# Cross attention of a two-layer decoder: 32-row products in four row groups, replaced by 128-row products with block-diagonal queries

## The chip, the cores and the metric

One Trainium2 chip, one core of it. The metric is device time in microseconds (us) of one execution, the median of several runs. The kernel's engines are TensorE (PE in the profile, its weight loads PEld), VectorE (DVE), ScalarE (ACT), GpSimd (POOL) and SyncE (SP, which here only issues DMAs). The engines run side by side and meet at semaphores.

## The reference, cut to what matters

Eight batches of 100 query tokens and 361 context tokens, width 256. Two decoder layers, each with self attention, cross attention, a feed-forward part and a LayerNorm after each. The cross attention of layer 0 is

```
q = split_heads(query @ Wq.T + bq)        # 16 heads of 16
k = split_heads(key @ Wk.T + bk)
v = split_heads(value @ Wv.T + bv)
scores = einsum('bhqd,bhkd->bhqk', q, k) / sqrt(16)
scores = where(mask == 0, -1e9, scores)
out = einsum('bhqk,bhkd->bhqd', softmax(scores), v)
```

Layer 1 has the same without a mask, and an output matrix Wo behind it. All of it is float32. The kernel keeps that precision by splitting an operand into a high and a low part (names that end in H and L) and adding products of the parts.

## The kernel before, in words

The stages run in the order a0, x0, f0, a1, x1, f1; x0 and x1 are the two cross attentions, and the change lies in these. Both go through eight batches s, and each batch needs 16 heads times 3 chunks of keys (128, 128 and 105 context positions).

Keys of one batch lie in two tiles, `k2` and `k3`, of shape [128, 4, 362]: the 128 partitions are four quarters of 32 rows, one head in each quarter, and the 4 is the head group. In a quarter, `k2` holds the high and the low part of the key row by row, and `k3` the high part beside a row of ones. Queries lie in the same way in `q1` (the high part twice) and `q2` (the low part, and in the quarter's second row the negated maximum of each query's scores). So `k2`·`q1` + `k3`·`q2` is the score minus its maximum, and the exponential can read it at once.

The maximum comes first, from a product of its own. `maxima` (line 1590 and following; the product is line 1596) computes for one head the scores [100 queries x 362 keys] from 32 rows of `q1` and `k2` into PSUM bank 0 or 1, and VectorE takes the row maximum (line 1139; in x0 line 1136, which adds the mask's penalty on the way). 16 maxima of a batch are turned into rows by `max_rows` (line 1604), copied negated by ScalarE (`xmr`, line 754) and put into `q2` by one DMA (line 293).

`scores` (line 1632) makes, for one chunk, four banks of [keys x 400]: bank 2+j belongs to quarter j, and its 400 columns are 4 groups of 100 queries. Each product has 32 rows and 100 columns; products of the four quarters stand behind one another in the program. Per batch there are 3 chunks x 4 groups x 2 halves x 4 quarters = 96. In x0 the mask's penalty (`pens`, laid out by GpSimd in 32-row pieces, line 440) is added first by 16 products of 32 rows and 400 columns per chunk (line 1625) with a one-hot tile `turns`. ScalarE takes the exponential of the four banks in one instruction of 1600 columns (line 760), and `attend` (line 1647) multiplies the result with the values, 32 products per chunk.

The order on every engine is written out by hand. In TensorE's loop over s the maxima of batch s+1 stand between and inside the score blocks of batch s; `keys(s + 2, ...)` and `values(s + 2, ...)` (line 1429) project the context of the batch after next. A projected key half goes to ScalarE (`ksH`, line 660), VectorE (`ksL`, line 1039) and then by six DMAs (line 277) into `k2` and `k3`; the first maxima of batch s+2 open the next turn of the loop. In the program before, `attend(s, 1)` stands behind the second key half at the end of a turn. SyncE issues all DMAs from one queue, in order; each wait in it holds what is behind.

Of the kernel before, what the change touches and what calls it, by code (L numbers as in the profile page):

```python
# [9 lines left out]
B, S, D, S2 = 8, 100, 256, 361  # L10
T = B * S
P = 128
# [23 lines left out]
              a1=((0, 1536), (1536, 1536)), x1=((0, 1024), (1024, 1024), (2048, 1024)))  # L36
# [5 lines left out]
PW, TURN = 364, 25  # L42
# [16 lines left out]
def build(nc, xT, xtok_in, ctxT, mask, wa0, wx0, wa1, wx1, rw1, be2, we1, we2, wf1, cols_in, rows_in, out, LAYERS=6):  # L59
# [4 lines left out]
    with ctx:  # L64
# [18 lines left out]
        wraw = sb("wraw", [P, W_COLS // 2])  # L83
        bx, bq = sb("bx", [P, 4, KH]), sb("bq", [P, 2, KH])
# [26 lines left out]
        with ExitStack() as st:  # L111
            xa = dict(
                q1=[sb(f"q1_{n}", [P, G4, 2, S], R, st) for n in range(2)], q2=[sb(f"q2_{n}", [P, G4, 2, S], R, st) for n in range(2)],
                p=sb("xp", [P, 3, 4, G4, S], F32, st), qs=sb("qs", [P, KH, ST], F32, st), qst=[sb(f"qst{x}", [P, KH, ST], R, st) for x in "HL"],
                oT=sb("xoT", [P, ST * 2], F32, st), xb=sb("xb", [S, 2, D], F32, st), mx=sb("xmx", [S, 2, XH], R, st),
                mr=sb("xmr", [4, G4, S], R, st), rl=sb("xrl", [S, 2, XH], F32, st))
            with ExitStack() as st2:
                masked, later = sb("masked", [S, 2, S2], F32, st2), sb("pens_1", [P, 4, PW], R, st2)
                sb("pens_apart", [P, 142], F32, st2)
                xa.update(masked=masked, mrows=sb("mrows", [P, 4, PW], I32, st2), turns=sb("turns", [P, 4, S], R, st2),  # L120
                          pen=sb("pen", [S, 3, S2P], F32, st2), pens=[sb("pens_0", [P, 4, PW], R, st2), later])
            with ExitStack() as st2:
                xa.update(oH=sb("xoH", [P, 2, KH, S], R, st2), oL=sb("xoL", [P, 2, KH, S], R, st2), xo=sb("xo", [S, 2, D], F32, st2),
                          bo=sb("xbo", [S, D], F32, st2))
            sb("x_apart", [P, 6842], F32, st)
# [100 lines left out]
        def _(sp):  # L226
# [13 lines left out]
            for l in order:  # L240
# [10 lines left out]
                if l in ("a0", "a1") and order[-1] != l:  # L251
# [7 lines left out]
                    def masks(s):  # L259
                        if s >= 3:  # L260
                            sp.wait_ge(sem("x_mx"), 16 * (s - 2))
                        sp.dma_start(xa["pen"][:, s % 3], mask[0:S, s].bitcast(F32)).then_inc(sem(f"x_mraw{s % 3}"), 16)

                    def mask_rows(s):
                        sp.wait_ge(*((sem("x_pens"), s) if s else (sem("x_turns"), 1)))
                        for j in range(4):
                            sp.dma_start(xa["mrows"][32 * j:32 * j + TURN], mask[:, s, 0:PW].rearrange("(t i) k -> i t k", t=4)).then_inc(sem("x_mrows"), 16)

                    def keys(s):
                        sp.wait_ge(sem("x_kL"), 2 * s + 2)  # L270
                        if s < s0 + 3:
                            sp.wait_ge(sem("x_k3set"), 3 * int(x[1]) + s - s0 + 1)
                        else:
                            sp.wait_ge(sem("x_sp"), 3 * (s - 2))
# [4 lines left out]
                    def queries(j):  # L279
                        n = PAIRS * int(x[1]) + j  # L280
                        sp.wait_ge(sem("x_qL"), n + 1)
                        if j < 2:
                            sp.wait_ge(sem("x_q2set"), 2 * int(x[1]) + j + 1)
                        else:
                            sp.wait_ge(sem("x_sp"), 3 * (s0 + 2 * j - 2))
                        for to, i, half in (("q1", 0, 0), ("q1", 1, 0), ("q2", 0, 1)):
                            for e in range(2):
                                sp.dma_start(xa[to][j % 2][i::2, e::2].rearrange("p m b q -> p m (b q)").bitcast(F32),
                                             xa["qst"][half][64 * e:64 * e + 64].bitcast(F32)).then_inc(sem("x_" + to), 16)

                    def max_rows(s):
                        sp.wait_ge(sem("x_mr"), s + 1)
                        sp.dma_start(xa["q2"][s // 2 % 2][1::32, :, s % 2].bitcast(F32), xa["mr"][:].bitcast(F32)).then_inc(sem("x_m"), 16)
# [4 lines left out]
                    if x == "x0":  # L298
                        for s in range(3):
                            masks(s)  # L300
                        sp.wait_ge(sem("x_mzero"), 1)
                        for j in range(4):
                            sp.dma_start(xa["mrows"][32 * j:32 * j + TURN, :, 0:S].bitcast(F32),
                                         cols_in[0:S, COLS["ident"]:COLS["ident"] + S].rearrange("(t i) q -> i t q", t=4)).then_inc(sem("x_traw"), 16)
                        contexts(s0 + 1)
                        mask_rows(0)
                        keys(s0)
                        mask_rows(1)
                    else:
                        contexts(s0 + 1)  # L310
                if l in ("x0", "x1"):
                    if l == "x1":
                        keys(s0)
                    queries(0)
                    contexts(s0 + 2)
                    keys(s0 + 1)
                    queries(1)
                    max_rows(s0)
                    if l == "x0" and LAYERS > 3:
                        load_weights("a1", [0])  # L320
                    for s in range(s0, s0 + B):
                        t = s - s0
                        if l == "x0" and 1 < t + 1 < B:
                            mask_rows(s + 1)
# [1724 lines left out]
```

## Time and profile before

| | |
|---|---|
| median of 3 runs | 1148.82 us (1148.42 to 1158.46) |
| profiled execution | 1139.76 us |
| its span, first to last instruction | 1138.0 us |
| mean granted TensorE clock | 0.796 |
| PE busy | 908.5 us (80%), 7744 instructions |
| DVE / ACT / POOL busy | 589.1 / 332.8 / 373.3 us |
| chain that ended last, by engine | PE 59%, DVE 17%, issue 7%, ACT 5%, DMA 5%, POOL 3%, SPq 3% |

The profiled execution took 1139.76 us, of which 1138.0 us are the span; it is 9 us under the median of the runs. The granted clock is a share of full speed: TensorE runs at one of two levels, 2.4 GHz (1.0) or 1.2 GHz (0.5), and a value between is a mean over a stretch. The chain of waits is followed back from the last instruction, so its shares say which engine's work set the end. Idle time of an engine costs nothing where the chain runs elsewhere.

### The profile page before, as it was taken

The page shows a single profiled execution, that of the slowest core. Times are in us where ns is not written, and L with a number is a line of the kernel's source. Part 1 is how long each engine was busy: PE and PEld are TensorE (multiplying, and loading weights), DVE is VectorE, ACT ScalarE, POOL GpSimd, SP SyncE. Part 2 cuts the span into 40 slices and gives each one's busy share as a digit, 9 for nine tenths or more (in the row PEclk, how much of TensorE's full clock was granted, in tenths as well). Part 3 has the DMA queues.
Part 4 walks back from the last instruction along what each step waited for, and adds up shares of the span by engine and source line. Part 5 has one row for each costly group of instructions (what it writes and reads, how often), then busy time and mean ns, then how long its engine had stood idle before and what let it go on. Part 6 is the DMA issues. An engine that isn't in the chain of part 4 may idle for free.

```text
span 1138.0 us, 19322 instructions
## 1 busy us (share of the span) xinstructions
PE 908.5 (80%) x7744; PEld 798.3 (70%) x7744; DVE 589.1 (52%) x1131; ACT 332.8 (29%) x541; POOL 373.3 (33%) x219
## 2 busy tenths in 40 slices
PE   4997678886778697999956989876777887958994
PEld 4886467765666686999945868675565666758994
DVE  3765333434433153578667765654433444337886
ACT  2533123222222361543311121222223232312331
POOL 2624303235313231424034596942001020023441
PEclk9987666677665787999978999997677767568998
DMA  5202522233220211121010000015023222001210
GB/s 192 56 21 60 135 64 69 61 81 101 89 61 21 79 47 37 38 75 38 1 33 1 1 1 0 19 34 133 18 57 89 64 68 55 9 28 42 55 41 29
DMA packets 34804, 59.87 MB, mean 53 GB/s; under 512 B 5297, under 2 KB 27729, under 8 KB 33605
## 3 DMA queue, kind: packets, MB, share of 16 engines
q1 hardware_dynamic: 34186, 56.12, 17.2%
q10 hardware_dynamic: 542, 2.68, 0.7%
q8 instruction: 55, 0.90, 0.3%
q14 instruction: 21, 0.16, 0.0%
HBM read 35.16 MB, written 0.82 MB: 32 GB/s over the span
## 4 chain that ended last, share of the span: by engine, by line
PE 59%; DVE 17%; issue 7%; ACT 5%; DMA 5%; POOL 3%; SPq 3%; DVEq 0%; POOLq 0%; ACTq 0%
PE PB L1429 33%; PE PB L1632 5%; PE PB L1596 5%; PE PB L1647 4%; DMA k<-ksL 3%; PE PB L1874 3%; SPq L277 2%; PE PB L1625 2%; PE PB L1855 2%; ACT xp L760 2%; DVE xmx L1139 1%; DVE xn L954 1%; DVE kg L1309 1%; DVE ksL L1039 1%; PE PB L1655 1%
## 5 line engine op out<-in xcount | busy, mean ns | idle before, releaser
L1596 PE MATMUL PB<-k,q 32*100 32x362 f32 x256 | 97.2, 533 | 89.3 <-DMA k<-ksL 51.4
L1596 PEld LDWEIGHTS PB<-k,q 32*100 32x100 f32 x256 | 41.6, 216 | 121.8 <-DMA k<-ksL 54.1
L1136 DVE CUSTOM_DVE_ANT_0 masked<-PB,pen 100x361 f32<-100x361 f32 x128 | 64.7, 532 | 111.9 <-PE PB L1596 111.9
L760 ACT ACTIVATE xp<-PB 128x1600 f32<-128x1600 f32 (+1 forms) x48 | 71.8, 1497 | 161.3 <-PE PB L1632 161.3
L1139 DVE TENSOR_REDUCE xmx<-PB 100x1 fp32r<-100x361 f32 x128 | 63.8, 529 | 73.6 <-PE PB L1596 72.7
L1632 PE MATMUL PB<-q,k 32*128 32x100 f32 (+1 forms) x1536 | 91.6, 352 | 1.6 <-DMA q<-xmr 1.3
L1632 PEld LDWEIGHTS PB<-q,k 32*128 32x128 f32 (+1 forms) x1536 | 88.6, 274 | 3.6 <-issue 2.3
L1241 DVE TENSOR_TENSOR hL<-h,hH 128x400 fp32r<-128x400 f32 x64 | 63.3, 1003 | 22.9 <-ACT hH L840 22.9
L429 POOL TENSOR_TENSOR cL<-craw,cH 128x768 fp32r<-128x768 f32 x16 | 28.9, 1807 | 136.9 <-ACT cH L651 136.9
L556 POOL TENSOR_TENSOR vp<-a1v,rows 100x4096 f32<-100x4096 f32 x8 | 68.5, 8557 | 2.1 <-ACT a1v L869 2.1
L1647 PE MATMUL PB<-xp,xv 128*32 128x100 f32 (+1 forms) x1536 | 67.3, 345 | 0.1
L1429 PE MATMUL PB<-xH,slotH 128*128 128x256 f32 (+3 forms) x136 | 43.7, 321 | 26.1 <-DVE xL L1030 13.6
L1874 PE MATMUL PB<-a1pT,vp 100*128 100x100 f32 x512 | 59.0, 276 | 5.1 <-ACT a1pT L878 5.1
L1874 PEld LDWEIGHTS PB<-a1pT,vp 100*128 100x128 f32 x512 | 57.8, 192 | 6.6 <-issue 3.4
L440 POOL TENSOR_SCALAR pens<-mrows 128x1456 fp32r<-128x1456 int32 x8 | 41.0, 5120 | 63.3 <-DMA mrows<-mask_dram 63.1
L1647 PEld LDWEIGHTS PB<-xp,xv 128*32 128x32 f32 (+1 forms) x1536 | 51.9, 154 | 11.2 <-issue 9.1
L836 ACT ACTIVATE h<-PB,cols 128x400 f32<-128x400 f32 x64 | 38.6, 604 | 63.8 <-PE PB L1429 56.6
L400 POOL TENSOR_TENSOR rstd<-veps,mhalf 100x2 f32<-100x2 f32 x16 | 11.4, 714 | 117.4 <-DVE veps L949 117.1
L1855 PE MATMUL PB<-kg,qr 128*100 128x400 f32 x128 | 45.2, 507 | 5.9 <-DVE xL L998 3.0
L1429 PEld LDWEIGHTS PB<-xH,slotH 128*128 128x128 f32 (+1 forms) x136 | 29.0, 213 | 27.9 <-DVE xL L1030 13.6
L1039 DVE SCALAR_TENSOR_TENSOR ksL<-PB,bx,ksH 128x362 fp32r<-128x362 f32 x32 | 18.6, 587 | 56.2 <-ACT ksH L660 56.2
L1429 PE MATMUL PB<-hH,w2H 128*128 128x400 f32 x128 | 45.2, 353 | 1.8 <-ACT cwb L844 1.8
(287 smaller groups left out, 2518.0 us busy)
## 6 DMA issues: line engine op xcount, KB each, us to landing
k<-ksH SPq DMA_DIRECT2D x64, 181.0 KB, 3.1
f0raw<-we_dram SPq DMA_DIRECT2D x8, 1024.0 KB, 4.9
craw<-ctxT_dram SPq DMA_DIRECT2D x16, 384.0 KB, 4.0
k<-ksL SPq DMA_DIRECT2D x32, 181.0 KB, 3.2
f1raw<-wf_dram SPq DMA_DIRECT2D x12, 384.0 KB, 3.2
mrows<-mask_dram SPq DMA_DIRECT2D x32, 142.2 KB
q<-qstH SPq DMA_DIRECT2D x32, 100.0 KB, 2.6
wraw<-wx_dram SPq DMA_DIRECT2D x5, 512.0 KB, 3.7
```

The source lines that it names most:

```text
L440: nc.gpsimd.tensor_scalar(flat(xa["pens"][s % 2][:]), flat(xa["mrows"][:]), 0.0, -MASKED, ALU.is_equal, ALU.mult).then_inc(sem("x_pens"), 1)
L556: nc.gpsimd.tensor_tensor(a1["vp"][:, b].rearrange("p h (g d) -> p h g d", g=XH), a1["v"][:, b].rearrange("p (g d) -> p g d", g=XH).unsque ...
L760: nc.scalar.activation(xa["p"][0:CHUNK[c], c].rearrange("p j g q -> p j (g q)"), PB[0:CHUNK[c], 2:6, 0:2 * ST], ACT.Exp).then_inc(sem("x_e ...
L1136: ins = nc.vector.tensor_tensor_reduce(xa["masked"][:, h % 2], sc, xa["pen"][:, s % 3, 0:S2], 1.0, -3e38, ALU.add, ALU.max, at)
L1139: ins = nc.vector.tensor_reduce(at, sc, AX.X, ALU.max)
L1241: nc.vector.tensor_tensor(f0["hL"][:, m // 8 % 2, m % 8], f0["h"][:, m % 4], f0["hH"][:, m // 8 % 2, m % 8].bitcast(F32), ALU.subtract).th ...
L1429: ins = nc.tensor.matmul(out_, x, y, start=first and n == 0, stop=end and n == len(steps) - 1)
L1596: nc.tensor.matmul(PB[0:S, h % 2, 0:NK], xa["q1"][s // 2 % 2][rr, h // 4, s % 2], xa["k2"][s % 3][rr, h // 4], start=True, stop=True).then ...
L1632: ins = nc.tensor.matmul(PB[0:size, 2 + j, S * gr:S * gr + S], xa[k_][s % 3][rr, gr, kc], xa[q_][slot][rr, gr, s % 2], start=l == "x1" and ...
L1647: ins = nc.tensor.matmul(o, xa["v"][0:CHUNK[c], at:at + 32], xa["p"][0:CHUNK[c], c, h % 4, h // 4], start=c == 0 and h < 4, stop=c == 2, s ...
L1855: ins = nc.tensor.matmul(PB[0:S, k, 0:400], a1["qr"][:, t, S * b:S * b + S], a1["kg"][:, t, b, 4 * k:4 * k + 4].rearrange("p h k -> p (h k ...
L1874: ins = nc.tensor.matmul(PB[:, 6, S * t:S * t + S], a1["vp"][:, b, h, P * t:P * t + P], a1["pT"][:, b, S * h:S * h + S], start=h == 0, sto ...
```

## The change: what it does

Queries become block-diagonal. `q1b` and `q2b` are tiles [128, 4, 4, 100] in which copy j holds quarter j of the query and zeros in the other quarters. A product of all 128 rows with copy j then gives the head of quarter j alone. `q1b` (three of them) is zeroed once per layer by VectorE and filled per batch by four ScalarE copies of 32 x 400; `q2b` (two) is made per batch by one GpSimd product of 128 x 1600 with a mask `quarter`.

- `maxima` uses all 128 rows: `q1b[:, j, g]` (100 columns) against `k2[:, g]` (362 columns). The count stays 16 per batch.
- `scores(s, n, k)` covers one chunk and one head group: one product of `k2` and one of `k3` with all four quarters as 400 columns. 24 products per batch in the place of 96; in x0 12 penalty products more, [100 rows x 400 columns], in the place of 48. The penalty in 32-row pieces, its DMAs and `turns` go.
- A batch is six units (two pairs of head groups x three chunks) over two banks each, in turn banks 2-3 and 4-5. Exponentials are six of 800 columns, in the place of three of 1600; `attend` is two of 48 products, in the place of three of 32. `attend(s, 0)` stands ahead of unit 5, and `attend(s, 1)` behind unit 0 of the next turn, so no attend is left behind the second key half.
- Maxima of batch s+1 stand in runs of 2, 2, 2, 3, 3 and 4 ahead of the units, not inside them.
- Rows of the maxima go in two halves of eight heads: twice two turns, two ScalarE copies, and eight DMAs of one row in the place of one DMA.
- Biases are added into `xtok` in place; weights of a1 come in three pieces in the place of two; some tiles share memory. The values, the key projections and the self attentions are as before.

The products on TensorE:

```diff
-                            rr = slice(32 * (h % 4), 32 * (h % 4) + 32)
-                            nc.tensor.matmul(PB[0:S, h % 2, 0:NK], xa["q1"][s // 2 % 2][rr, h // 4, s % 2], xa["k2"][s % 3][rr, h // 4],
+                            nc.tensor.matmul(PB[0:S, h % 2, 0:NK], xa["q1b"][s % 3][:, h % 4, h // 4], xa["k2"][s % 3][:, h // 4],
                                              start=True, stop=True).then_inc(sem("x_mp"), 1)
...
+                    def scores(s, n, k):
+                        gp, c = n // 3, n % 3
+                        size, gr, bank = CHUNK[c], 2 * gp + k, 2 + 2 * (n % 2) + k
...
+                        if n % 3 == 0 and k == 0:
+                            pe.wait_ge(sem(f"x_m{gp}"), 64 * (s + 1))
+                        free(bank, "x_exp", 6 * s + n + 1)
+                        if l == "x0":
+                            nc.tensor.matmul(PB[0:size, bank, 0:2 * ST], xa["pen"][:, s % 3, kc], identR[0:S, 0:S].unsqueeze(1).broadcast_to([S, 4, S]),
+                                             start=True, stop=False)
+                        nc.tensor.matmul(PB[0:size, bank, 0:2 * ST], xa["k2"][s % 3][:, gr, kc], xa["q1b"][s % 3][:, :, gr], start=l == "x1", stop=False)
+                        ins = nc.tensor.matmul(PB[0:size, bank, 0:2 * ST], xa["k3"][s % 3][:, gr, kc], xa["q2b"][s % 2][:, :, gr], start=False, stop=True)
```

The block-diagonal tiles, `q2b` on GpSimd and then `q1b` on ScalarE:

```diff
+                    def block_queries(s):
+                        g.wait_ge(sem("x_q2"), 32 * (s // 2 + 1))
+                        if s >= s0 + 2:
+                            g.wait_ge(sem("x_sp"), 6 * (s - 1))
+                        nc.gpsimd.tensor_tensor(xa["q2b"][s % 2][:], xa["q2"][:, :, s % 2].bitcast(F32).unsqueeze(1).broadcast_to([P, 4, G4, S]),
+                                                quarter[:].unsqueeze(2).unsqueeze(3).broadcast_to([P, 4, G4, S]), ALU.mult).then_inc(sem("x_q2b"), 1)
...
+                    def block_queries(s):
+                        act.wait_ge(sem("x_q1"), 64 * (s // 2 + 1))
...
+                        for j in range(4):
+                            rr = slice(32 * j, 32 * j + 32)
+                            nc.scalar.activation(xa["q1b"][s % 3][rr, j], xa["q1"][rr, :, s % 2].bitcast(F32), ACT.Copy).then_inc(sem("x_q1b"), 1)
```

The rows of maxima on SyncE:

```diff
+                    def max_rows(s, gp):
+                        sp.wait_ge(sem("x_mr"), 2 * s + gp + 1)
+                        sp.wait_ge(sem("x_q2b"), s + 1)
+                        for j in range(4):
+                            sp.dma_start(xa["q2b"][s % 2][1:2, j, 2 * gp:2 * gp + 2].bitcast(F32), xa["mr"][j:j + 1].bitcast(F32)).then_inc(sem(f"x_m{gp}"), 16)
```

One turn of the loop on TensorE:

```diff
+                        unit(0, 0, 1)
                         if t:
+                            attend(s - 1, 1)
+                        max_rows(s, 1)
+                        unit(1, 2, 3)
                         if t and t + 2 < B:
                             values(s + 2, 0, 7)
                             values(s + 2, 1, 7)
                         if t:
                             outputs(s - 1)
+                        unit(2, 4, 5)
+                        if t and t + 2 < B:
+                            values(s + 2, 2, 7)
+                        unit(3, 6, 7, 8)
+                        if t + 1 < B:
+                            max_rows(s + 1, 0)
+                        unit(4, 9, 10, 11)
                         if t + 2 < B:
                             keys(s + 2, 0, 7)
+                        attend(s, 0)
+                        unit(5, 12, 13, 14, 15)
                         if t + 2 < B:
+                            keys(s + 2, 1, 7)
```

## Rows read from the trace of the kernel before

**Rows 1.** Busy time by stretch: x0's loop, f0, a1, x1's loop; columns as printed.
```profile
core 0: us, PE busy (x) PEld busy (x) DVE busy (x) ACT busy (x) POOL busy (x), PEclk, DMA share, GB/s
139.00:382.00 243.00, 186.43 (x2292) 157.54 (x2292) 90.69 (x292) 62.20 (x81) 69.54 (x38) 0.63 0.24 68
441.00:562.00 121.00, 120.80 (x657) 120.72 (x657) 74.47 (x97) 45.68 (x97) 33.68 (x10) 0.98 0.10 36
627.00:763.00 136.00, 122.15 (x861) 101.55 (x861) 88.15 (x83) 30.55 (x57) 99.89 (x34) 0.99 0.04 11
806.00:1003.00 197.00, 157.62 (x1944) 129.04 (x1944) 75.96 (x167) 62.00 (x79) 18.75 (x16) 0.68 0.19 52
```

**Rows 2.** What PE waited for in x0's loop: us in total, times, longest us.
```profile
PE PB L1596 <- DMA k<-ksL: 26.8, 6, 5.0
PE PB L1596 <- DVE xmx L1136: 20.4, 20, 3.4
```

**Rows 3.** The same in x1's loop.
```profile
PE PB L1596 <- DMA k<-ksL: 24.6, 6, 5.3
PE PB L1596 <- DVE xmx L1139: 9.7, 19, 0.6
```

**Rows 4.** First maxima of a turn, timeline of PE: start us, us, idle before.
```profile
197.28 0.62 PE L1596 MATMUL PB<-k,q 32*100 32x362 f32 x2 [3.25 <-DMA k<-ksL]
330.90 0.62 PE L1596 MATMUL PB<-k,q 32*100 32x362 f32 x2 [5.04 <-DMA k<-ksL]
...
856.85 0.41 PE L1596 MATMUL PB<-k,q 32*100 32x362 f32 x2 [3.54 <-DMA k<-ksL]
967.23 0.51 PE L1596 MATMUL PB<-k,q 32*100 32x362 f32 x2 [4.05 <-DMA k<-ksL]
```

**Rows 5.** Chain of waits at the end of one turn in x1: start us, us, what.
```profile
850.57 0.55 ACT ksH L660
...
851.14 0.61 DVE ksL L1039
...
851.77 0.62 SPq L277
...
853.74 3.07 DMA k<-ksL
```

**Rows 6.** Six us of x1 that follow the wait at 856.85; columns as in Rows 1.
```profile
858.00:864.00 6.00, 6.00 (x64) 4.94 (x64) 2.31 (x5) 2.01 (x2) 0.76 (x1) 0.51 0.65 170
```

**Rows 7.** PE and PEld busy of the score products (L1632) alone, in both loops.
```profile
139.00:382.00 243.00, 44.66 (x768) 46.90 (x768) 0.63 0.24 68
806.00:1003.00 197.00, 46.93 (x768) 41.67 (x768) 0.68 0.19 52
```

**Rows 8.** The same for the penalty products (L1625), x0's loop.
```profile
139.00:382.00 243.00, 37.23 (x384) 25.94 (x384) 0.63 0.24 68
```

**Rows 9.** Score and attend products of x1's timeline: start us, us, count at the end.
```profile
985.34 1.95 PE L1632 MATMUL PB<-q,k 32*128 32x100 f32 x32
859.09 1.56 PE L1647 MATMUL PB<-xp,xv 105*32 105x100 f32 x32
867.20 0.89 PE L1647 MATMUL PB<-xp,xv 128*32 128x100 f32 x32
```

**Rows 10.** Groups of instructions: count, busy us, mean ns, idle before.
```profile
L440 POOL TENSOR_SCALAR pens<-mrows 128x1456 fp32r<-128x1456 int32 x8 | 41.0, 5120 | 63.3 <-DMA mrows<-mask_dram 63.1
L563 POOL TENSOR_TENSOR a1z<-a1z,a1rs 100x1600 f32<-100x1600 f32 x8 | 22.9, 2865 | 29.9 <-DVE a1rs L1324 29.9
L748 ACT ACTIVATE qstH<-qs 128x400 fp32r<-128x400 f32 x8 | 4.3, 537 | 0.3
L760 ACT ACTIVATE xp<-PB 128x1600 f32<-128x1600 f32 x32 | 48.1, 1505 | 156.1 <-PE PB L1632 156.1
```

**Rows 11.** x0's residual sum on VectorE: ns min/median/max, first and last start.
```profile
L1159 DVE TENSOR_TENSOR res<-res,xb x8: 424/1524/3286, 177.6 to 375.8; 100x256 f32<-100x256 f32 x8
```

**Rows 12.** Zeroing a query tile, and issuing the row of maxima: ns min/median/max.
```profile
L1121 DVE MEMSET q<- x2: 725/725/725, 107.5 to 773.4; 128x800 f32 x2
L293 SPq DMA_DIRECT2D q<-xmr x16: 573/602/663, 136.9 to 982.9; - x16
```

**Rows 13.** Landing of the first row of maxima in x1, chain of waits.
```profile
804.47 1.85 DMA q<-xmr
```

More of the change, by code:

```diff
@@ L259, in masks @@
                     def masks(s):
[L260 to L267, printed above, removed]
+                        if s:
+                            sp.wait_ge(sem("x_pen"), s)
+                        sp.dma_start(xa["mraw"], mask[:, s].bitcast(F32)).then_inc(sem("x_mraw"), 16)
                     def keys(s):
@@ L298, in _ @@
                     if x == "x0":
[L299 to L306, printed above, removed]
+                        masks(0)
+                    contexts(s0 + 1)
+                    if x == "x0":
                         keys(s0)
-                        mask_rows(1)
-                    else:
-                        contexts(s0 + 1)
+                        masks(1)
                 if l in ("x0", "x1"):
@@ new lines, in max_rows, with exponentials @@
+                    def max_rows(s, gp):
+                        act.wait_ge(sem("x_msp"), 2 * s + gp + 1)
+                        if s or gp:
+                            act.wait_ge(sem("x_m0" if gp else "x_m1"), 64 * (s + gp))
+                        nc.scalar.activation(xa["mr"][:].rearrange("p g q -> p (g q)"), PB[0:4, 7, 0:ST], ACT.Copy, scale=-1.0).then_inc(sem("x_mr"), 1)
+                    def exponentials(s, n):
+                        gp, c, bank = n // 3, n % 3, 2 + 2 * (n % 2)
+                        act.wait_ge(sem("x_sp"), 6 * s + n + 1)
@@ L776, in _ @@
                         upper_keys(s0 + 1, m, 6 - m)
+                    block_queries(s0)
                     context_values(s0 + 1, 0, 4)
@@ L1187, in _ @@
                         even = (t - 2) // 2 if t >= 2 and t % 2 == 0 else None
-                        maxima(s + 1, range(0, 6))
+                        maxima(s + 1, range(0, 5))
                         if l == "x1" and even is not None and even:
@@ L1699, in _ @@
                     values(s0 + 2, 1, 6)
-                    maxima(s0, 6, 7, 8, 9)
-                    values(s0 + 2, 2, 7)
-                    maxima(s0, *range(10, XH))
-                    max_rows(s0)
+                    maxima(s0, 6, 7, 8)
+                    max_rows(s0, 0)
+                    maxima(s0, 9, 10, 11)
+                    values(s0 + 2, 2, 5)
+                    maxima(s0, 12, 13, 14, 15)
                     for s in range(s0, s0 + B):
@@ L1706, in _, with unit @@
                         even = (t - 2) // 2 if t >= 2 and t % 2 == 0 else None
-                        maxima(s + 1, 0, 1)
-                        scores(s, 0, (0, 1))
-                        maxima(s + 1, 2)
-                        scores(s, 0, (2, 3))
-                        maxima(s + 1, 3)
+                        def unit(n, *heads):
+                            maxima(s + 1, *heads)
+                            scores(s, n, 0)
+                            scores(s, n, 1)
+                        unit(0, 0, 1)
                         if t:
-                            attend(s - 1, 2)
+                            attend(s - 1, 1)
+                        max_rows(s, 1)
+                        unit(1, 2, 3)
                         if t and t + 2 < B:
                             values(s + 2, 0, 7)
-                        maxima(s + 1, 4, 5)
-                        if t and t + 2 < B:
                             values(s + 2, 1, 7)
@@ L1720, in _ @@
                             outputs(s - 1)
[L1722 to L1727 removed]
+                        unit(2, 4, 5)
+                        if t and t + 2 < B:
+                            values(s + 2, 2, 7)
+                        unit(3, 6, 7, 8)
+                        if t + 1 < B:
+                            max_rows(s + 1, 0)
@@ L1728, in _ @@
+                        unit(4, 9, 10, 11)
                         if t + 2 < B:
                             keys(s + 2, 0, 7)
-                        maxima(s + 1, 10, 11)
-                        maxima(s + 1, 12, 13)
-                        scores(s, 2, (0, 1))
-                        maxima(s + 1, 14, 15)
-                        scores(s, 2, (2, 3))
-                        if t and t + 2 < B:
-                            values(s + 2, 2, 7)
-                        if t + 1 < B:
-                            max_rows(s + 1)
+                        attend(s, 0)
```

289 lines of the change are left out of this document (127 added, 162 removed).

## The prediction

> **What bounds the kernel now.** I read the busy time by stretch first. In f0 and a1 TensorE is granted 0.98 and 0.99 of its clock, in the loops of x0 and x1 only 0.63 and 0.68, though TensorE is busy for 186.43 of 243 us and 157.62 of 197 us there [rows 1]. The reader is to see that the two stages of the change are TensorE's, at little over its lower level (0.5, 1.2 GHz), while no other engine is busy for half of either loop. The list of waits comes next: the rest of TensorE's time is mostly two waits, for the DMA that brings new keys (26.8 and 24.6 us, six times each) and for VectorE's maxima (20.4 and 9.7 us) [rows 2, 3]. The chain of waits shows what the key wait is made of: from the end of the second key half, ScalarE 0.55, VectorE 0.61, then issues in SyncE's queue of 0.62 each up to the fourth, and 3.07 until it lands [rows 5], 850.57 to 856.81, some 6.3 us in which TensorE has little to do. Behind such a wait it works at half clock: 0.51 over six us of full work [rows 6]. A turn takes (330.90 - 197.28)/4 = 33.4 us in x0 and (967.23 - 856.85)/4 = 27.6 us in x1 [rows 4].
>
> **The change part by part**, first at the clock of before.
>
> Score products. The nearest price of a 128-row product with 400 columns is f0, whose 657 products, nearly all of that shape, take 120.80 us at clock 0.98: 184 ns [rows 1]. x0 gets 8 x 36 = 288 of them, x1 8 x 24 = 192. At full clock that is 53 and 35 us, at the lower level twice that; at the mean clocks of now 288 x 184/0.63 = 84 us and 192 x 184/0.68 = 52 us. They replace 44.66 + 37.23 = 81.9 us in x0 and 46.93 us in x1 [rows 7, 8]. So +2 and +5 us at an equal clock: four columns streamed for one before, and no gain of itself. That this is no worse is because the 32-row products overlapped little: 32 of them took 1.95 us, 61 ns each [rows 9], where 100 columns alone at half clock are 2 x 184/4 = 92 ns.
>
> The Trainium skill ("TensorE: Matmul & The Clock Gate", section Part 3: Packing small matmuls, row/col tiling) has four 32-row products in different row groups run at once, with a measured 3.07 times gain. By that rule 92 ns would have been 30, and the sum would be worse by 1536 x (61 - 30) ns = 48 us; the 61 ns of the trace do not show that factor. The rule pushes towards the slower rival below.
>
> Maxima. Same count and columns, but three of 16 stood inside a score block and shared the array with it. 21 per layer, 362 columns each, 0.17 us at full and 0.33 at half clock (184 ns x 362/400): some +4 us per layer. Runs of 3, 3 and 4 on two banks leave 1 + 1 + 2 = 4 waits for VectorE per turn; x1's waits average 9.7/19 = 0.51 us [rows 3], so seven turns cost 14.3 us: +5 in x1. In x0 the 20.4 us hold long ones, up to 3.4 [rows 2], where VectorE's residual sum is stretched from 0.42 to as much as 3.29 us [rows 11] beside GpSimd's 5.12 us penalty work [rows 10], which goes. 14.3 plus three residuals of some 1.7 us is 19.4: about 0.
>
> Cover of the key wait. The wait's own chain is untouched, but attend(s, 1) no longer stands in it: 32 products, 1.56 us at half clock [rows 9], six times: +9 us per layer (+5 at 0.89).
>
> Queries and rows. GpSimd gets a product of 128 x 1600 per batch, 2.87 us by the nearest row, and loses 5.12 in x0 [rows 10]; it waits for the scores of two batches earlier alone, about a turn ahead of its readers. ScalarE gets four copies at under 0.54 us, and six exponentials for three (1505 ns for 1600 columns, 537 for 400, so about 0.86 each, +0.6 per batch) [rows 10]; the copies stand behind the second key half, inside the key wait, and ScalarE is busy only 62 us in each loop [rows 1]. SyncE issues eight rows for one, at 0.60 [rows 12]. The second half's chain (turn, copy, four issues, 1.85 until the last lands [rows 13]) takes some 6 us, and two units, the values and the outputs cover it before unit 3 asks; key DMAs wait behind the first half's issues, which end some 4 us before. So 0, and if that cover fails it is a rival.
>
> Ahead of the loops: three tiles of 1600 columns to zero for two of 800, 3 x 1.45 - 1.45 = +2.9 on VectorE [rows 12], the GpSimd product before a context split (+2.9), four copies before the first maximum (+2), less the first row's landing and issue, now under the second half of the maxima (-2.5). Much of it lies side by side: from -1 to +8 for both layers, I take +5.
>
> At an equal clock then: x0 +2 +4 +0 +9 = +15, x1 +5 +4 +5 +9 = +23, heads +5: **+43 us**.
>
> **The clock** decides. The trace grants full clock in f0, whose work is full-height products back to back [rows 1]; the change makes maxima and scores of that kind, so I expect half clock only behind the key wait. With six us of it [rows 6] in some 20 us of TensorE's work per turn, full work runs at (14 + 6/2)/20 = 0.85; for the gaps in the last batches I take 0.82. TensorE's 186 us plus 6 of x0's added products shrink by 192 x (1 - 0.63/0.82) = 44 us, x1's 158 plus 9 by 167 x (1 - 0.68/0.82) = 29 us. x0: -44 + 15 = -29; x1: -29 + 23 = -6; heads +5: **-30 us**. The working stands on the profiled execution of 1139.76 us (span 1138.0), which becomes 1110; the median of the runs was 1148.82, 9 us over it, and the same step off the median gives **1118 us**. The clock that no row shows is bounded by 0.63 / 0.68 (nothing gained, +43) and by 0.98 (x0 192 x (1 - 0.63/0.98) = 69, x1 167 x (1 - 0.68/0.98) = 51, so 43 - 120 = -77); 0.82 lies nearer to f0 because the products do.
>
> **Rivals.**
> 1. *The clock stays* (slower). The key wait is longer by the lost attend, the runs of maxima have holes for VectorE, and TensorE drops again in each turn; a product that streams four times the columns then pays in full. Place: scores and maxima at 0.6 to 0.68. Price +43, less some 10 for the residual that GpSimd no longer stretches: +33, 1182. For it: half clock follows each key wait today [rows 6]. Against it: f0 and a1 hold 0.98. It decides when the granted clock of the loops is under about 0.74, where the sum is zero.
> 2. *The clock rises, a new wait takes it.* The rows of the maxima come late to unit 3 or unit 0, SyncE being held at times by the query DMAs that wait for GpSimd. At 2 us in each of 14 turns, 28 us: about 1147, no change. For it: one queue, eight issues for one, 4.8 us of issuing per batch. Against it: the 6 us of cover.
> 3. *More than I count.* Half clock for only two or three us per turn and the last two batches at full clock: 0.92 instead of 0.82, another 192 x 0.63 x (1/0.82 - 1/0.92) = 16 and 167 x 0.68 x 0.13 = 15 us: 1087.
>
> **How the numbers follow.** Forecast 0.50, rival 1 0.17, rival 2 0.20, rival 3 0.13. About 1% (11.5 us) is what a measurement tells from no change. The forecast's own range is 1100 to 1135; with a few in a hundred of rival 2 falling to either side: faster 0.63, within 1% 0.20, slower 0.17. The range reaches down to rival 3's 1087 and up past rival 2's to 1160, which leaves out rival 1 and little else.
>
> **What would show it.** In the profile after: score products at about 0.18 to 0.2 us each where the clock is full; granted clock near 0.8 in both loops; key waits of six per layer, each 1 us or more longer than now; x1's waits for maxima near 14 us; the residual sum near 0.42 us; waits for `xmr` DMAs near zero. The prediction is wrong if the clock stays under 0.74, if TensorE waits for `xmr` by more than 10 us in a loop, or if the key wait has become longer than its 6.3 us chain, which would say that a queue ahead of it is late.

## The result and the profile after

The changed kernel takes 1105.62 us (median of four runs, 1102.74 to 1107.29) against 1148.76 of before: a ratio of 0.960, with a 95% interval of 0.955 to 0.966. Its profiled execution took 1106.56 us (span 1104.8), 33.2 us less than the profiled one of before, whose 1139.76 us lie 6 to 9 us under the medians of before. Of one kernel below, b_score_tall, three of the four runs took over 1.5% longer than its shortest, 1169.73 us, and only that one is compared.

First the busy time of the two loops, each from its first score product to its last attend product: of before,

```profile
139.00:373.50 234.50, 184.65 (x2284) 156.52 (x2284) 87.04 (x280) 60.65 (x77) 67.77 (x35) 0.63 0.25 71
806.50:1000.00 193.50, 157.49 (x1944) 129.03 (x1944) 73.82 (x160) 61.49 (x78) 17.32 (x14) 0.67 0.19 52
```

and of after; columns as in [rows 1]:

```profile
133.60:346.70 213.10, 153.25 (x1419) 129.89 (x1422) 78.03 (x284) 78.47 (x133) 54.40 (x37) 0.86 0.23 64
777.60:968.20 190.60, 138.66 (x1367) 115.75 (x1370) 74.56 (x163) 79.09 (x134) 34.28 (x20) 0.87 0.22 56
```

| | x0 loop | x1 loop | all else |
|---|---|---|---|
| TensorE busy | 184.65 to 153.25: -31.4 | 157.49 to 138.66: -18.8 | |
| TensorE idle | 49.9 to 59.9: +10.0 | 36.0 to 51.9: +15.9 | |
| length | -21.4 | -2.9 | -8.9 |
| predicted | -29 | -6 | +5 |

The loops became shorter because the granted clock rose from 0.63 and 0.67 to 0.86 and 0.87; TensorE's idle time grew. Two thirds of the gain are x0's. The last column comes from the stretch between the first maximum of a layer and its first score: 21.7 and 15.7 us before, 15.8 and 10.1 after.

What TensorE waits for now, x0's loop and then x1's (us, times, longest), against [rows 2, 3]:

```profile
PE PB L1605 <- DMA k<-ksL: 36.5, 6, 7.2
PE PB L1605 <- DVE xmx L1146: 16.4, 25, 2.4
PE PB L1630 <- DMA q2b<-xmr: 4.9, 2, 2.8
...
PE PB L1605 <- DMA k<-ksL: 33.1, 6, 6.6
PE PB L1605 <- DVE xmx L1149: 10.6, 23, 1.3
PE PB L1632 <- DMA q2b<-xmr: 6.7, 3, 2.9
```

The key wait has the same chain as in [rows 5], here from the chain of waits of one turn of x1 (start us, us):

```profile
847.06 0.57 ACT ksH L653
...
847.65 0.61 DVE ksL L1050
...
848.28 0.67 SPq L271
...
850.32 3.18 DMA k<-ksL
```

From the end of the key projections at 847.03 to the landing at 853.50 it takes 6.5 us. TensorE's timeline shows what follows such a wait, and the same kind of work later in the turn (start us, us):

```profile
828.20 0.93 PE L1605 MATMUL PB<-k,q1b 128*100 128x362 f32 x2 [5.04 <-DMA k<-ksL]
828.92 0.54 PE L1632 MATMUL PB<-q1b,k 128*128 128x400 f32 x1
829.25 0.54 PE L1633 MATMUL PB<-q2b,k 128*128 128x400 f32 x1
...
834.58 0.60 PE L1656 MATMUL PB<-cols,xoT 128*100 128x128 f32 x4
834.93 0.58 PE L1605 MATMUL PB<-k,q1b 128*100 128x362 f32 x2
835.35 0.35 PE L1632 MATMUL PB<-q1b,k 128*105 128x400 f32 x1
835.54 0.35 PE L1633 MATMUL PB<-q2b,k 128*105 128x400 f32 x1
835.72 0.34 PE L1632 MATMUL PB<-q1b,k 128*105 128x400 f32 x1
```

Products overlap, so starts are what to read, not durations: score products start 0.33 us apart behind the wait and 0.18 to 0.19 us apart six us later, which is the lower level of the clock and the upper one. Two stretches of six us behind key waits, x0 and x1, confirm it with 0.58 and 0.54 (last three columns: clock, DMA share, GB/s; the second begins with the last 0.5 us of its wait):

```profile
164.00:170.00 6.00, 6.00 (x65) 5.23 (x64) 1.56 (x7) 1.55 (x3) 2.82 (x3) 0.58 0.04 13
853.00:859.00 6.00, 5.46 (x60) 4.66 (x61) 1.34 (x3) 1.55 (x3) 2.65 (x1) 0.54 0.18 54
```

The residual sum of [rows 11] no longer stretches:

```profile
L1169 DVE TENSOR_TENSOR res<-res,xtok x8: 424/425/427, 173.9 to 349.1; 100x256 f32<-100x256 f32 x8
```

### The profile page after: what moved, and what is told of

Read it like the earlier page. It is cut to its first block, busy times and chain, and to the rows that moved or that the text cites. A ratio compares the mean times of both kernels' runs of the same rounds, so it can differ in the third digit from the quotient of the medians.

```text
span 1104.8 us, 16712 instructions
## 1 busy us (share of the span) xinstructions
PE 857.4 (78%) x6304; PEld 758.3 (69%) x6304; DVE 585.7 (53%) x1134; ACT 375.7 (34%) x669; POOL 377.7 (34%) x229
## 4 chain that ended last, share of the span: by engine, by line
PE 56%; DVE 16%; issue 7%; SPq 5%; DMA 5%; POOL 5%; ACT 4%; DVEq 0%; POOLq 0%; ACTq 0%
PE PB L1439 30%; PE PB L1605 5%; PE PB L1648 4%; PE PB L1873 3%; PE PB L1632 3%; DMA k<-ksL 3%; PE PB L1633 3%; PE PB L1854 2%; SPq L271 2%; SPq L291 2%; PE PB L1630 2%; SPq L284 2%; DVE xn L964 1%; DVE kg L1319 1%; DMA q2b<-xmr 1%
## 5 line engine op out<-in xcount | busy, mean ns | idle before, releaser
L1605 PE MATMUL PB<-k,q1b 128*100 128x362 f32 x256 | 91.9, 414 | 102.6 <-DMA k<-ksL 69.6
L762 ACT ACTIVATE xp<-PB 128x800 f32<-128x800 f32 (+1 forms) x96 | 80.3, 838 | 215.0 <-PE PB L1633 215.0
L1605 PEld LDWEIGHTS PB<-k,q1b 128*100 128x100 f32 x256 | 41.9, 188 | 133.2 <-DMA k<-ksL 72.3
L1149 DVE TENSOR_REDUCE xmx<-PB 100x1 fp32r<-100x361 f32 x128 | 63.4, 529 | 78.2 <-PE PB L1605 76.6
L1146 DVE CUSTOM_DVE_ANT_0 slotH<-PB,pen 100x361 fp32r<-100x361 f32 x64 | 34.2, 534 | 92.7 <-PE PB L1605 92.3
L1632 PE MATMUL PB<-q1b,k 128*128 128x400 f32 (+1 forms) x192 | 75.4, 392 | 8.7 <-DMA q2b<-xmr 6.7
L1633 PE MATMUL PB<-q2b,k 128*128 128x400 f32 (+1 forms) x192 | 73.9, 385 | 0.0
L394 POOL TENSOR_TENSOR rstd<-veps,mhalf 100x2 f32<-100x2 f32 x16 | 11.4, 711 | 140.7 <-DVE veps L959 140.6
L469 POOL TENSOR_TENSOR q2b<-q,quarter 128x1600 fp32r<-128x1600 f32 x16 | 45.6, 2853 | 26.9 <-PE PB L1633 13.6
L1648 PE MATMUL PB<-xp,xv 128*32 128x100 f32 (+1 forms) x1536 | 51.2, 296 | 0.9 <-ACT xp L762 0.9
L1648 PEld LDWEIGHTS PB<-xp,xv 128*32 128x32 f32 (+1 forms) x1536 | 43.0, 133 | 11.9 <-issue 10.7
L1632 PEld LDWEIGHTS PB<-q1b,k 128*128 128x128 f32 (+1 forms) x192 | 41.0, 213 | 11.0 <-DMA q2b<-xmr 7.9
L1439 PE MATMUL PB<-xH,w1H 128*128 128x400 f32 x128 | 45.4, 355 | 1.1 <-ACT h L846 1.1
```

The costliest lines, as they stand in the source:

```text
L469: nc.gpsimd.tensor_tensor(xa["q2b"][s % 2][:], xa["q2"][:, :, s % 2].bitcast(F32).unsqueeze(1).broadcast_to([P, 4, G4, S]), quarter[:].uns ...
L762: nc.scalar.activation(xa["p"][0:CHUNK[c], c, 2 * gp:2 * gp + 2].rearrange("p g j q -> p g (j q)"), PB[0:CHUNK[c], bank:bank + 2, 0:2 * ST ...
L1149: ins = nc.vector.tensor_reduce(at, sc, AX.X, ALU.max)
L1439: ins = nc.tensor.matmul(out_, x, y, start=first and n == 0, stop=end and n == len(steps) - 1)
L1605: nc.tensor.matmul(PB[0:S, h % 2, 0:NK], xa["q1b"][s % 3][:, h % 4, h // 4], xa["k2"][s % 3][:, h // 4], start=True, stop=True).then_inc(s ...
L1632: nc.tensor.matmul(PB[0:size, bank, 0:2 * ST], xa["k2"][s % 3][:, gr, kc], xa["q1b"][s % 3][:, :, gr], start=l == "x1", stop=False)
```

## The experiments

| kernel | median us (range) | ratio to before, 95% | clock over the span |
|---|---|---|---|
| b_max_tall | 1138.5 (1136.29 to 1139.62) | 0.992 [0.989, 0.995] | 0.831 |
| b_score_tall | 1188.02 (1169.73 to 1192.47) | none formed | 0.817 |
| b_both_tall | 1114.02 (1107.52 to 1115.21) | 0.970 [0.962, 0.978] | 0.882 |
| after_again | 1102.29 (1101.54 to 1108.34) | 0.963 [0.955, 0.970] | 0.882 |
| a_max_32 | 1162.5 (1161.03 to 1164.12) | 1.015 [1.011, 1.019] | 0.833 |
| a_six_apart | 1138.5 (1129.68 to 1144.32) | 0.993 [0.990, 0.996] | 0.856 |
| a_six_together | 1115.16 (1112.79 to 1122.87) | 0.975 [0.969, 0.980] | 0.877 |
| a_rows_late | 1109.17 (1106.21 to 1110.44) | 0.968 [0.964, 0.972] | 0.886 |
| a_attend_late | 1099.24 (1096.74 to 1102.62) | 0.960 [0.956, 0.964] | 0.885 |
| a_spread | 1087.16 (1085.25 to 1092.1) | 0.950 [0.945, 0.954] | 0.879 |
| a_keys_early | 1068.33 (1067.03 to 1072.31) | 0.932 [0.926, 0.938] | 0.894 |
| a_keys_early_spread | 1056.16 (1049.58 to 1063.67) | 0.918 [0.910, 0.927] | 0.884 |

Labels with b_ edit the kernel before, those with a_ the changed kernel; after_again is the changed kernel unedited, and the runs below are set against its 1102.29 us. They were taken in several sessions, in which the kernel before had medians of 1145.8 to 1147.5 us.

The mean clock of a loop counts TensorE's idle time too. To part the clock from the work, the next table goes through the trace product by product: the time of each, to the start of the next, times the clock level granted in it. The sum is the work, in us at full clock; divided by the busy time it is the clock while busy. A change of height is a step from a 32-row product to one of more rows, or back. Each cell has x0's loop and then x1's.

| kernel | busy, us | clock while busy | work, us at full clock | changes of height |
|---|---|---|---|---|
| before | 183.9, 156.8 | 0.58, 0.63 | 106.6, 98.0 | 57, 57 |
| b_max_tall | 180.1, 153.1 | 0.68, 0.73 | 122.0, 111.5 | 89, 89 |
| b_both_tall | 157.6, 134.4 | 0.83, 0.89 | 130.5, 119.6 | 0, 0 |
| after | 153.2, 138.7 | 0.86, 0.86 | 131.7, 119.3 | 0, 0 |
| after_again | 152.3, 135.6 | 0.87, 0.88 | 131.9, 119.9 | 0, 0 |
| a_six_together | 159.4, 143.3 | 0.85, 0.85 | 134.6, 122.4 | 28, 28 |
| a_six_apart | 173.1, 151.8 | 0.81, 0.84 | 139.3, 127.7 | 82, 82 |
| a_max_32 | 185.1, 155.0 | 0.72, 0.78 | 133.0, 120.5 | 83, 83 |

### Height alone: one kind of product, the other, both

The theory was that full-height products as such raise the clock. The program before, in its own order, got its maxima at 128 rows (b_max_tall), its score and penalty products (b_score_tall), or both (b_both_tall). Without block-diagonal queries such a product sums four heads. The penalty products change likewise, 4 per chunk in the place of 16.

```diff
 # maxima, b_max_tall
-  xa["q1"][s // 2 % 2][rr, h // 4, s % 2], xa["k2"][s % 3][rr, h // 4],
+  xa["q1"][s // 2 % 2][:, h // 4, s % 2], xa["k2"][s % 3][:, h // 4],
 # scores, b_score_tall: one product of 400 columns for four of 100
-  for j in range(4):
-      rr = slice(32 * j, 32 * j + 32)
-      ins = nc.tensor.matmul(PB[0:size, 2 + j, S * gr:S * gr + S], xa[k_][s % 3][rr, gr, kc], xa[q_][slot][rr, gr, s % 2], ...
+  ins = nc.tensor.matmul(PB[0:size, 2 + gr, 0:2 * ST], xa[k_][s % 3][:, gr, kc],
+                         xa[q_][slot][:, gr, s % 2].unsqueeze(1).broadcast_to([P, 4, S]), ...
```

> The kernel before, with the maxima's products alone made 128 rows high (same 362 columns, same order, same waits; the product then sums over the four heads of a group, so the values are not the reference's). Theory, the height of the products decides the granted clock: the clock of the loops goes from 0.63 / 0.68 to some 0.70 to 0.75, which is worth about -20 us; the overlap of the maxima with the score blocks is lost, +8 us; 1137 us. Rival, the new order brings the clock and height alone costs array time: clock unchanged, 1157 us.

> The kernel before, with scores and penalty alone as 24 and 12 products of 128 rows and 400 columns per batch in the same order (the queries' columns are repeated four times in the place of block-diagonal ones, so the values are not the reference's; maxima keep 32 rows). Theory, height decides the clock: 0.75 to 0.85 in the loops, about -35 us, against +7 us for the products at an equal clock; 1120 us. Rival, order decides: clock unchanged, +7 us, 1156 us. A row-packing rule in which 32-row products overlap threefold: +50 us, 1199 us.

> The kernel before with both edits, maxima and scores of 128 rows, nothing of the new order. Theory, height decides: clock 0.82 to 0.88 as in the changed kernel, time 1110 to 1118 us, most of the change's gain; what is left to the changed kernel is GpSimd's penalty work, the residual sum and the start of each layer, less the longer key wait. Rival, order decides: clock under 0.72, 1155 to 1165 us.

b_both_tall gave 1114.02, as the theory had it: tall products, without the new order and without the work of making the tiles, are worth 33 of the 45 us that lie between the medians of before and after_again in the same session. Its queries are not block-diagonal, so the zeros of those tiles are not what raises the clock. (Its loop of x0 takes 224.6 us, of x1 179.4; after_again has 209.2 and 186.0, so the rest of the change gains 15 us in x0 and loses 7 in x1.) In the scores the height changed together with the columns, 400 for 100; in the maxima the columns stayed. b_max_tall, where the height of the maxima alone changed, gave 1138.5, a small gain, with the clock of the loops at 0.72 and 0.75. b_score_tall contradicts the theory: slower than before, though more of its products are tall. Its shortest run, 1169.73, lies 9 us over the longest one of before that any session gave (1160.45). It differs from b_both_tall only in its 32-row maxima. Whether alternating heights cost TensorE this time needed runs of its own.

### What a 32-row product costs among tall ones

```diff
 # maxima; a_max_32: in every head; a_six_apart: heads 0, 2, 4, 6, 9, 12 (the first of each run);
 # a_six_together: heads 9, 10, 11 and 13, 14, 15 (two blocks); the other heads keep slice(0, 128)
+rr = slice(32 * (h % 4), 32 * (h % 4) + 32)
-xa["q1b"][s % 3][:, h % 4, h // 4], xa["k2"][s % 3][:, h // 4],
+xa["q1b"][s % 3][rr, h % 4, h // 4], xa["k2"][s % 3][rr, h // 4],
```

> The changed kernel itself, unedited, on the chip of these runs, as the mark for the others: 1103 to 1108 us, clock 0.85 to 0.87 in the loops, by either theory.

> The changed kernel with the maxima alone back at 32 rows (the quarter of q1b and k2 of their head, same columns, order and waits); values are the reference's. Theory, an array that goes from 32-row to 128-row products and back loses time at each passage: the 74 us between the scores alone made tall (1188) and both made tall (1114) come back here, as a run of maxima stands ahead of each of 96 units: 1150 to 1180 us, with the products' own durations little changed. Rival, only the granted clock is lost by low products: clock 0.79 to 0.82 in the loops, 1115 to 1125 us.

> The changed kernel, in which the first maximum of every run (heads 0, 2, 4, 6, 9 and 12, six of the 16 of a batch) is computed from 32 rows of q1b and k2 and the other ten from 128; the numbers computed are the same. TensorE then goes from 128-row products to a 32-row one and back six times per turn, as often as where all 16 maxima have 32 rows, which took 1162.5 against 1102.3 us. If the passage between heights is what costs (by its own time and by the clock that it leaves), this run gives nearly all of that back: 1145 to 1165 us and a granted clock of 0.83 to 0.85 over the span. If it is the share of 32-row products that holds the clock down, 6/16 of 60 us: 1120 to 1130 us, as in the run in which six stand together.

> The changed kernel, in which again six of the 16 maxima of a batch have 32 rows, but in two blocks: heads 9 to 11 ahead of unit 4 and heads 13 to 15 ahead of unit 5. As many 32-row products as in the run before, but two passages each way per turn in the place of six. If the passage costs, a third of the price of a_six_apart over the changed kernel: 1112 to 1125 us, well under the run with six apart. If it is the share of 32-row products, 1120 to 1130 us, the same as with six apart.

All 16 maxima back at 32 rows cost 60 us. Six of them cost 36 us when each stands alone among tall products, and 13 us in two blocks. The same six products at prices of 36 and 13, close to the ratio of the places, 6 to 2: the passage between heights costs. But the number of 32-row products counts as well: a_max_32 has as many changes of height as a_six_apart and ten more 32-row maxima per batch, and takes 24 us more. (So six apart came out between its two theories, 1145 to 1165 and 1120 to 1130 us.) The timeline of a_six_apart shows one passage, at the same point of the turn as the rows from 834.58 above:

```profile
858.55 0.60 PE L1657 MATMUL PB<-cols,xoT 128*100 128x128 f32 x4
859.08 0.74 PE L1606 MATMUL PB<-k,q1b 32*100 32x362 f32 x2
859.66 0.34 PE L1633 MATMUL PB<-q1b,k 128*105 128x400 f32 x1
859.84 0.34 PE L1634 MATMUL PB<-q2b,k 128*105 128x400 f32 x1
```

From the transposes to the first maximum it is 0.53 us where it was 0.35, and from there over a 32-row and a 128-row maximum to the first score 0.58 where it was 0.42: 0.18 + 0.16 = 0.34 us for one way in and one out. The Trainium skill ("TensorEngine Tiling (Array Packing)", section Tiling Modes) says that a change of tiling mode drains TensorE; these runs agree, at up to 0.34 us for there and back. This place is the dearest: at the upper level of the clock the way in took 0.17 us more behind transposes, 0.09 behind projections, and nothing more behind attend products.

Six places in each of 16 batches at 0.34 would be 33 us, and two 11; the spans grew by 1133.7 - 1100.3 = 33.4 and 1111.0 - 1100.3 = 10.7 us. The match is partly chance, as most places are cheaper, TensorE waits 10 us less for VectorE in a_six_apart (20.1 against 29.7), and the clock fell too. By the table, an estimate: of the 37 us by which TensorE's busy time grew in the loops of a_six_apart, the work at the clock of after_again is 17 and the clock 20; in a_six_together 6 and 9.

In a_max_32 it is nearly all the clock: the work stayed (131.9 to 133.0 and 119.9 to 120.5), and the clock while busy fell from 0.87 and 0.88 to 0.72 and 0.78, which is 50 of 52 us. (The theory's range, 1150 to 1180 us, was met, but not by the passages' own time.) The projections of keys and values, which the edit does not touch, show it in x0 above all: their busy time (PE, PEld, then the mean clock) in a_max_32,

```profile
140.50:382.00 241.50, 39.26 (x186) 37.59 (x186) 0.74 0.19 53
815.00:1021.00 206.00, 35.80 (x222) 34.54 (x222) 0.79 0.20 51
```

and in the changed kernel:

```profile
133.60:346.70 213.10, 29.86 (x186) 28.26 (x186) 0.86 0.23 64
777.60:968.20 190.60, 34.19 (x222) 32.92 (x222) 0.87 0.22 56
```

Why low products hold the clock down no run shows. The program before paid no such passage between maxima and scores, since both had 32 rows, but it paid others, to its projections and attend products: a timeline of x1, at the lower level, has the first projection behind two maxima 0.38 us ahead of the next, and then 0.21.

```profile
862.16 0.62 PE L1596 MATMUL PB<-k,q 32*100 32x362 f32 x2
862.71 0.58 PE L1429 MATMUL PB<-slotH,cH 128*128 128x256 f32 x1
863.09 0.41 PE L1429 MATMUL PB<-slotL,cH 128*128 128x256 f32 x1
863.30 0.41 PE L1429 MATMUL PB<-slotH,cL 128*128 128x256 f32 x1
```

The change took these away too, 57 changes of height in each loop.

### Which terms of the sum hold: rows, attend, runs, keys

Four edits of the order in the changed kernel. a_rows_late undoes the early first row of maxima; a_attend_late gives the key wait its attend back; a_spread breaks the runs of three and four; a_keys_early moves the key projections one place ahead on TensorE, ScalarE and VectorE.

```diff
 # a_rows_late (TensorE; ScalarE's copy likewise)
 maxima(s0, 6, 7, 8)
-max_rows(s0, 0)
 maxima(s0, 9, 10, 11)
 values(s0 + 2, 2, 5)
 maxima(s0, 12, 13, 14, 15)
+max_rows(s0, 0)
 # a_attend_late
-attend(s, 0)
 unit(5, 12, 13, 14, 15)
 keys(s + 2, 1, 7)
+attend(s, 0)
 # a_spread, in unit()
-maxima(s + 1, *heads)
+maxima(s + 1, *heads[:2])
 scores(s, n, 0)
+maxima(s + 1, *heads[2:])
 scores(s, n, 1)
 # a_keys_early
-unit(3, 6, 7, 8)
+maxima(s + 1, 6, 7, 8)
+keys(s + 2, 0, 7)
+unit(3)
 unit(4, 9, 10, 11)
-keys(s + 2, 0, 7)
+keys(s + 2, 1, 7)
 attend(s, 0)
 unit(5, 12, 13, 14, 15)
-keys(s + 2, 1, 7)
```

> The changed kernel with the first half's row of maxima of the first batch taken behind all 16 maxima, as before, not behind the first nine. Theory, the earlier row is what made the start of each layer shorter than I had summed: first maximum to first score 15.8 and 10.1 us go to 19 to 21 and 12 to 14, +6 to +9 us, 1110 to 1114 us. Rival, the start is shorter because its 16 maxima run at a higher clock: under +2 us.

> The changed kernel with attend(s, 0) put back behind the second key half, at the end of a turn, as the kernel before had its attend. Theory, the key wait's length is set by its own chain and the attend was cover: 12 turns x 1.2 us less of key wait, 1088 to 1093 us. Rival, the attend's place ahead of unit 5 covers VectorE there, and its going opens as much: 1100 to 1106 us.

> The changed kernel with the third and fourth maximum of a run moved between the two score halves of its unit, so no run is longer than two. Theory, runs of three and four leave TensorE waiting for VectorE in two banks: the 29 us of such waits fall to 10 to 15, time 1085 to 1092 us. Rival, maxima stand ahead of the unit for a reason (scores finish later, so the exponential and what hangs on it): waits fall, time 1100 to 1110 us all the same.

> The changed kernel with the two key halves of batch s+2 one place earlier on every engine: the first between unit 3's maxima and its scores, the second behind unit 4, ahead of attend and unit 5 (ScalarE's and VectorE's shares moved with them). Theory, the key wait of 5 to 7 us at the end of a turn is its chain of 6.3 us with nothing beside it: attend and unit 5, about 3.5 us, then lie beside it, and half clock behind it becomes shorter; 12 turns x 3.5 = -42 us and a few for the clock, 1055 to 1065 us, key waits 25 to 35 us in all. Rival, the chain moves with what is ahead of it in ScalarE's and SyncE's order (the exponential of unit 4, the rows of maxima): -10 to -20 us, 1083 to 1095 us.

> Both edits, keys early and no run of maxima longer than two. Theory, the two waits are separate and their gains add: 1105 - 42 - 18 = 1045 us, between 1038 and 1052. Rival, less work ahead of the keys leaves as much key wait as spread maxima save: 1055 to 1065 us, as keys early alone.

**Rows.** a_rows_late is 6.9 us slower by the medians, 4.1 by the spans; the intervals of the two ratios overlap, so the timing alone does not settle it. From the first maximum to the first score it takes 19.5 and 15.1 us, where after_again takes 17.3 and 11.5, together 5.8 us more. So of the 9 us that the change won outside the loops, some 4 to 7 come from one step: the first eight heads' rows are on their way while the other maxima run.

For the other runs the list of TensorE's waits over the whole run is the view; first after_again (VectorE's maxima are L1146 in x0 and L1149 in x1):

```profile
PE PB L1605 <- DMA k<-ksL: 69.8, 12, 7.1
PE PB L1605 <- DVE xmx L1146: 18.3, 29, 2.4
...
PE PB L1605 <- DVE xmx L1149: 11.4, 25, 1.3
```

**Attend.** a_attend_late:

```profile
PE PB L1605 <- DMA k<-ksL: 50.5, 11, 5.7
PE PB L1605 <- DVE xmx L1146: 22.9, 29, 2.4
PE PB L1605 <- DVE xmx L1149: 16.9, 25, 1.4
```

The key wait fell by 19 us, as the lost cover of the prediction had it, yet the kernel gained only 3, which its interval does not tell from nothing. Ten of the 19 came back as waits for VectorE: without the attend between unit 4 and the four maxima of unit 5, VectorE has not caught up when these come. The attend covers one wait or the other. The theory of 1088 to 1093 fell; the rival was nearly met.

**Runs.** a_spread gained 15 us. Its waits for VectorE went from 18.3 and 11.4 us to 8.8 and 3.4, 18 us less, with the key wait unmoved at 69.9:

```profile
PE PB L1605 <- DMA k<-ksL: 69.9, 12, 7.1
...
PE PB L1605 <- DVE xmx L1146: 8.8, 12, 2.4
...
PE PB L1605 <- DVE xmx L1149: 3.4, 6, 1.3
```

**Keys.** a_keys_early gained 34 us:

```profile
PE PB L1606 <- issue: 20.5, 6, 3.5
PE PB L1606 <- DVE xmx L1146: 18.9, 28, 2.4
PE PB L1606 <- DMA k<-ksL: 17.1, 6, 3.1
```

The wait ahead of the first maximum of a turn now ends half the time at the keys and half at something that the profile does not name ("issue"), 37.6 us together instead of 69.8: 32 us less, nearly the whole gain. The clock rose to 0.90 in both loops. (The theory had 1055 to 1065 us; 1068.33 lies just above.)

With both edits the kernel takes 1056.16 us, the fastest here, 12 us under a_keys_early alone. The two gains sum to 49 us and 46 came; as its four runs lie 14 us apart, they add up as far as this tells, though the sum that was expected, 1045, was not reached. The profiled execution, 1062.66 us, has a new wait, for ScalarE's copies into the block-diagonal tile (11.4 us; in a_keys_early 2.9):

```profile
PE PB L1606 <- DMA k<-ksL: 14.4, 5, 3.3
PE PB L1606 <- issue: 14.2, 4, 3.5
PE PB L1606 <- ACT q1b L749: 11.4, 4, 3.1
PE PB L1606 <- DVE xmx L1146: 9.6, 14, 2.4
```

## Why the prediction was right, and where its steps were not

The direction and the mechanism held: tall products raise the clock, and that outweighs what they cost. The total came close, -30 us predicted from profile to profile and -33.2 measured, but that is in part luck. The two largest terms, the clock's gain and the price of the taller products, were both far too small, and the misses cancelled in good part.

- **The clock's gain**, -44 and -29 us, was more than that. The forecast of 0.82 was near (0.86 and 0.87), and half clock behind the key waits was right (0.58, 0.54). What failed is the formula, which gives the mean clock of a whole loop, 0.63 and 0.68, to the work in it. While TensorE idled, the clock of before was at 0.82 and 0.88; while it worked, at 0.58 and 0.63. Products that the change left alone show it, the projections of before:

```profile
139.00:373.50 234.50, 51.56 (x186) 42.37 (x186) 0.63 0.25 71
806.50:1000.00 193.50, 54.96 (x222) 45.46 (x222) 0.67 0.19 52
```

After, the same products take 29.86 and 34.19 us, 0.58 and 0.62 of this, where the mean clocks would have 0.73 and 0.77. (By the same reckoning as in the table their own clock went from 0.57 and 0.63 to 0.96 and 0.97, so they gained more than the rest.) By the table the changed kernel's work would take 227 and 191 us at the clock of before: the clock gave 74 and 52 us.

- **Score products and maxima at an equal clock** were put at +6 in x0 and +9 in x1. By the table TensorE's work grew by 25 and 21 us at full clock, which is 43 and 34 us at the clock of before. With the clock's -74 and -52 that makes the -31 and -18 us of busy time. The step that failed most is the one that let only the three maxima inside score blocks share the array, +4 per layer. Maxima ran side by side outside them too: behind a key wait, at half clock, a pair of before starts 0.32 us ahead of its first score,

```profile
940.53 0.62 PE L1596 MATMUL PB<-k,q 32*100 32x362 f32 x2 [5.15 <-DMA k<-ksL]
940.85 1.09 PE L1632 MATMUL PB<-q,k 32*128 32x100 f32 x16
```

and the pair at 828.20 above 0.72. b_max_tall, with tall maxima alone, has 15 and 14 us of the added work at full clock, 27 and 22 at the clock of before, in part for its 32 more changes of height in each loop. From there to b_both_tall, for scores and penalty, it is 8.5 and 8.1, or 28 us for both layers at the clock of before, where +2 and +5 were put. So some 21 us more came on these products than was priced; this is an estimate, as the changes of height went from 89 to none between the two runs. The packing rule of the Trainium skill ("TensorE: Matmul & The Clock Gate", section Part 3: Packing small matmuls, row/col tiling) that the prediction set beside its sum gave an estimate of 48 us more; these runs have under half of that.

- **Cover of the key wait**, +9 each: 26.8 to 36.5 and 24.6 to 33.1 us, so +9.7 and +8.5. That term held. A sign that the prediction had named against itself was there, though: a key wait longer than its 6.3 us chain. Four of the twelve were, the longest 7.2 and 6.6 us. In the two turns with these no issue in SyncE's queue came late; the last DMA took 3.8 and 3.2 us to land. That giving the cover back gains next to nothing (a_attend_late) it did not see.
- **Waits for VectorE**, 0 in x0 and +5 in x1: -4.0 (20.4 to 16.4) and +0.9 (9.7 to 10.6, not 14.3). The residual sum at 0.42 us held.
- **Rows at no cost**: not quite. TensorE waited 4.9 and 6.7 us for them, in two and three turns, where before it waited 1.6 and 1.3; the cover of 6 us was there in the others. That is under the 10 us in a loop that the prediction named as a sign of its second rival.
- **Ahead of the loops**, +5: about -9 came, against a sum whose best end was -1. One missed step is the early first half of the rows, priced at -2.5 and worth 4 to 7; that leaves some 10 us of the 14, which no run here accounts for.
- **Profile to median.** The same step was taken off the median of before, 9 us over its profiled run. The changed kernel's median lies 1 us under its profiled run, so 1118 became 1105.62: most of the miss in the total is that gap. By the medians -31 us was forecast and -43 came.

What the prediction did not contain at all is the passage between heights. The changed kernel has none in its loops, because maxima and scores were changed together; it made either half a poor guide to the whole: the maxima alone gained 1%, the scores alone lost 2%.

## What to carry to other kernels

Where TensorE runs at its lower level although it is busy, full-height products can pay for four times the columns; but change all neighbouring products together, because a single 32-row product among tall ones cost up to 0.34 us in passages here, and with many of them the clock fell. When a sum trades work against the clock, take the clock of the busy time: the mean of a stretch with waits in it was too high here. When a cover is moved, ask which second wait it was covering: here the same attend hid either keys or maxima. The wait that a faster engine lays bare is best attacked at its start: the key projections one place earlier, with no other edit, gave 34 us, three quarters of what the change itself gave.

## What the runs showed of the hardware that was not expected

- A 32-row maximum among 128-row products, at the upper clock level: on the way in 0.17 us more behind transposes, 0.09 behind projections and none behind attend products; on the way out 0.16 us more.
- In the loops of before the clock stood higher while TensorE idled (0.82 and 0.88) than while it worked on 32-row products and the rest (0.58 and 0.63).
- With 16 maxima of 32 rows per batch among 128-row products the granted clock of the loops was 0.74 and 0.79; with 16 of 128 rows 0.86 and 0.87, in the same order and with key waits of the same size (68.5 and 69.6 us).
- VectorE's residual sum took 424 to 427 ns in all eight cases once GpSimd's 5.12 us penalty work was gone; before, up to 3286 ns [rows 10, 11], and in b_both_tall, which keeps that work at the higher clock, up to 3858 ns.
